# Dense rows of the first top layer as one stacked fp32r product

### What does this kernel compute?

```python
e = stack([tbl_m[ids[:, m]] for m in range(40)], axis=1)      # [1024, 40, 16]
x = e
for k in (k0, k1, k2):                                        # 128 outputs each
    x = einsum('bhd,bmd,ohm->bod', x, e, k)
    outputs.append(sum(x, axis=-1))
z = concatenate(outputs, axis=1)                              # [1024, 384]
h = concatenate([z, dense_ctx], axis=1)                       # dense_ctx: [1024, 16]
h = maximum(h @ W_top1 + b_top1, 0)                           # W_top1: [400, 512]
h = maximum(h @ W_top2 + b_top2, 0)                           # [512, 256]
y = h @ W_top3                                                # [256, 1]
```

### Which lines change?

The dense product becomes one fp32r product. The 16 weight rows stand three times on the partitions (at 0, 32 and 64), as do the 16 dense columns; ScalarE rounds both to fp32r, and VectorE replaces the third copy of the weights and the second copy of the columns by what the rounding dropped. One contraction then sums high x high, high x low and low x high. The weights are made once, at slot 17 of group 8; the columns once per quarter, at the same slot or, for the last quarter, behind the last group. The raw weights land in `h1`, which is free until then.

```diff
-        w1_sb, w1d_sb = sb("w1_sb", [O, 3, H1]), sb("w1d_sb", [128, H1])
+        w1_sb = sb("w1_sb", [O, 3, H1])
+        w1d_parts = sb("w1d_parts", [128, H1], f32r)
-        dense_sb = sb("dense_sb", [128, QB])
+        dense_sb, dense_parts = sb("dense_sb", [128, QB]), sb("dense_parts", [128, QB], f32r)
+        w1d_raw = h1[:, 0:2, :].rearrange("p o b -> p (o b)")
+        DENSE_AT = 0, 32, 64
+        LATE = 9
...
+            def load_dense(q):
+                if q > 0:
+                    sp.wait_ge(dense_hi_ready, q)
+                    sp.wait_ge(dense_lo_ready, q)
+                for at in DENSE_AT:
+                    sp.dma_start(dense_sb[at:at + F_DENSE, :], dense_t[:, q * QB:(q + 1) * QB]
+                                 ).then_inc(dense_loaded, 16)
...
-            sp.dma_start(w1d_sb[0:F_DENSE, :], w1_dense).then_inc(late_loaded, 16)
+            for at in DENSE_AT:
+                sp.dma_start(w1d_raw[at:at + F_DENSE], w1_dense).then_inc(late_loaded, 16)
...
                 if g > 0 and g % QG == 0:
-                    wait_taken(sp, ("h1", g // QG - 1, NH1 - 1))
-                    sp.dma_start(dense_sb[0:F_DENSE, :], dense_t[:, g // QG * QB:(g // QG + 1) * QB]
-                                 ).then_inc(dense_loaded, 16)
+                    load_dense(g // QG)
...
             def open_h1(q, o):
                 f, hp = slice(o * 128, (o + 1) * 128), bank_of(("h1", q, o))[:, 0:QB]
                 wait_bank(("h1", q, o))
-                pe.wait_ge(dense_loaded, q * 16 + 16)
                 nc.tensor.matmul(hp, w1_sb[:, 0, f], z0[:, q * QB:(q + 1) * QB], start=True, stop=False)
-                nc.tensor.matmul(hp, w1d_sb[:, f], dense_sb[:, :], start=False, stop=False)
+                pe.wait_ge(w1d_lo_ready, 1)
+                pe.wait_ge(dense_lo_ready, q + 1)
+                nc.tensor.matmul(hp, w1d_parts[:, f], dense_parts[:, :], start=False, stop=False)
...
+            def round_w1d():
+                act.wait_ge(late_loaded, LATE * 16)
+                nc.scalar.activation(w1d_parts[:, :], w1d_raw, ACT.Copy).then_inc(w1d_hi_ready, 1)
+
+            def round_dense(q):
+                act.wait_ge(dense_loaded, (q + 1) * len(DENSE_AT) * 16)
+                if q > 0:
+                    act.wait_ge(made, PLACE["h1", q - 1, NH1 - 1] + 1)
+                nc.scalar.activation(dense_parts[:, :], dense_sb[:, :], ACT.Copy).then_inc(dense_hi_ready, 1)
...
                     for what in top_after(g, s):
+                        if what == ("z2", 0, 0):
+                            round_w1d()
+                        if what[0] == "z2":
+                            round_dense(what[1])
                         take_top(*what)
...
             for g in range(NG):
                 group(g)
+            round_dense(NQ - 1)
             keep_gram(NG - 1, 2)
...
+            def low_w1d():
+                dve.wait_ge(w1d_hi_ready, 1)
+                n = slice(DENSE_AT[2], DENSE_AT[2] + F_DENSE)
+                nc.vector.tensor_tensor(w1d_parts[n], w1d_raw[n], w1d_parts[n].bitcast(f32), ALU.subtract
+                                        ).then_inc(w1d_lo_ready, 1)
+
+            def low_dense(q):
+                dve.wait_ge(dense_hi_ready, q + 1)
+                n = slice(DENSE_AT[1], DENSE_AT[1] + F_DENSE)
+                nc.vector.tensor_tensor(dense_parts[n], dense_sb[n], dense_parts[n].bitcast(f32), ALU.subtract
+                                        ).then_inc(dense_lo_ready, 1)
...
             for g in range(NG):
                 group(g)
+            low_dense(NQ - 1)
             sum_tile(NG - 1, NT - 1)
             low_x2(NG - 1, NT - 1)
```

More of the change, by code:

```diff
@@ L240, in cin_tower @@
         gram_made, gram_kept = sem("gram_made"), sem("gram_kept")
+        w1d_hi_ready, w1d_lo_ready = sem("w1d_hi_ready"), sem("w1d_lo_ready")
+        dense_hi_ready, dense_lo_ready = sem("dense_hi_ready"), sem("dense_lo_ready")
         STORES = LP + WRAP // LM
+        DENSE_AT = 0, 32, 64
+        LATE = 9
         def dmas(g, n):
@@ L338, in _ @@
             sp.dma_start(b2_sb[:, :], b2).then_inc(late_loaded, 16)
-            sp.dma_start(dense_sb[0:F_DENSE, :], dense_t[:, 0:QB]).then_inc(dense_loaded, 16)
+            load_dense(0)
             sp.wait_ge(blocks_set, 2)
@@ L507, in group @@
                             if q == 0:
-                                pe.wait_ge(late_loaded, 7 * 16)
+                                pe.wait_ge(late_loaded, LATE * 16)
                             third_layer(q)
@@ L604, in take_top @@
                 if kind == "h1":
+                    act.wait_ge(w1d_lo_ready, 1)
                     nc.scalar.activation(h1[:, o, :], ps[:, 0:QB], ACT.Relu, bias=b1_sb[:, o:o + 1]
@@ L653, in _ @@
             keep_gram(NG - 1, 3)
-            act.wait_ge(late_loaded, 7 * 16)
             take_top("z2", NQ - 1, 0)
@@ L760, in group @@
                         sum_x1(g + 1)
+                    for kind, q, o in top_after(g, s):
+                        if kind == "z2":
+                            if q == 0:
+                                low_w1d()
+                            low_dense(q)
+            def low_w1d():
[8 more added lines that the diff above has]
+                                        ).then_inc(dense_lo_ready, 1)
             nc.vector.memset(xq[:, 1], 0.0).then_inc(zeroed, 1)
-            nc.vector.memset(w1d_sb[:, :], 0.0).then_inc(zeroed, 1)
+            nc.vector.memset(w1d_raw, 0.0).then_inc(zeroed, 1)
             nc.vector.memset(dense_sb[:, :], 0.0).then_inc(zeroed, 1)
```

### What did one profiled run look like?

One profiled execution on the slowest core, in us unless ns is written; L12 is line 12 of the kernel. 1 busy time (PEld: TensorE's weight loads), 2 busy tenths in 40 slices (PEclk: granted clock), 3 DMA queues, 4 the chain that ended last, 5 costly groups with the idle time before them and its releaser, 6 DMA issues.

```text
span 1278.8 us, 21895 instructions
## 1 busy us (share of the span) xinstructions
PE 1236.6 (97%) x5424; PEld 1003.2 (78%) x5424; DVE 1063.1 (83%) x2890; ACT 1073.6 (84%) x3715; POOL 983.6 (77%) x868
## 2 busy tenths in 40 slices
PE   0889999999999999999999999999999999999999
PEld 0678887888887888888888888888888788888877
DVE  5779999999739999999946999999992799999970
ACT  2679999999749999999947999999993899999991
POOL 7568888898827888888853888888882688888570
PEclk9999999999999999999999999999999999999999
DMA  5632222222302333322212122232230232222100
GB/s 164 209 88 73 68 50 65 59 75 74 77 5 73 77 77 77 77 75 71 58 31 72 37 61 67 74 76 77 77 77 6 72 77 76 74 68 54 35 6 1
DMA packets 174911, 86.49 MB, mean 68 GB/s; under 512 B 138111, under 2 KB 143295, under 8 KB 174528
## 3 DMA queue, kind: packets, MB, share of 16 engines
q1 hardware_dynamic: 164544, 82.46, 23.4%
q0 software_dynamic: 10240, 2.64, 2.4%
HBM read 75.85 MB, written 3.94 MB: 62 GB/s over the span
## 4 chain that ended last, share of the span: by engine, by line
PE 93%; SPq 2%; POOL 2%; DMA 1%; issue 1%; ACT 1%; DVE 0%; DVEq 0%; ACTq 0%; POOLq 0%
PE y_ps L436 23%; PE y_ps L440 23%; PE y_ps L437 22%; PE y_ps L461 4%; PE x_ps L424 4%; PE x_ps L425 4%; PE x_ps L427 4%; POOL rows L375 2%; PE gram_ps L452 2%; PE gram_ps L454 1%; PE gram_ps L453 1%; PE pair_ps L461 1%; PE y_ps L481 1%; SPq L304 1%; PE y_ps L468 1%
## 5 line engine op out<-in xcount | busy, mean ns | idle before, releaser
L574 ACT ACTIVATE sums<-y_ps,x0t 128x128 f32<-128x128 f32 x3072 | 860.3, 418 | 35.3 <-PE y_ps L440 25.1
L393 POOL TENSOR_TENSOR sums<-sums 128x512 f32<-128x512 f32 x512 | 667.2, 1303 | 197.5 <-ACT sums L574 174.7
L711 DVE SCALAR_TENSOR_TENSOR sums<-y_ps,x0t,sums 128x128 f32<-128x128 f32 x2048 | 574.4, 344 | 88.2 <-PE y_ps L440 60.5
L436 PE MATMUL y_ps<-k_hi,x_hi 128*128 128x512 f32 x1280 | 516.0, 403 | 4.5 <-ACT sums L574 3.4
L440 PE MATMUL y_ps<-k_hi,x_lo 128*128 128x512 f32 x1280 | 506.1, 395 | 0.0
L437 PE MATMUL y_ps<-k_lo,x_hi 128*128 128x512 f32 x1280 | 505.0, 395 | 0.0
L375 POOL DMA_INDIRECT rows<-in_tables,idx x320 | 312.0, 975 | 59.3 <-issue 50.6
L436 PEld LDWEIGHTS y_ps<-k_hi,x_hi 128*128 128x128 f32 x1280 | 241.3, 189 | 72.2 <-ACT sums L574 10.8
L440 PEld LDWEIGHTS y_ps<-k_hi,x_lo 128*128 128x128 f32 x1280 | 241.1, 188 | 56.8 <-DVE x_lo L696 0.4
L437 PEld LDWEIGHTS y_ps<-k_lo,x_hi 128*128 128x128 f32 x1280 | 242.0, 189 | 47.6
L681 DVE TENSOR_TENSOR pair_lo<-pair_ps,pair_hi 120x512 fp32r<-120x512 f32 x217 | 148.1, 682 | 58.1 <-PE x_ps L427 47.7
(11 more groups left out here) (58 smaller groups left out, 624.9 us busy)
## 6 DMA issues: line engine op xcount, KB each, us to landing
pair_hi<-x_rows SPq DMA_DIRECT2D x224, 240.0 KB
xa<-x_rows SPq DMA_DIRECT2D x32, 240.0 KB
rows<-in_tables,idx POOLq DMA_INDIRECT x320
blocks<-x0t_parts SPq DMA_DIRECT2D x256, 20.0 KB
x_rows<-rows SPq DMA_DIRECT2D x192, 20.0 KB, 1.7
gram<-in_k_t SPq DMA_DIRECT2D x1, 2560.0 KB, 11.3
k_sb<-in_k_t SPq DMA_DIRECT2D x1, 2560.0 KB, 9.4
xq<-x_rows SPq DMA_DIRECT2D x128, 16.0 KB
```

What stands on the lines that cost most here:

```text
L393: nc.gpsimd.tensor_tensor(total, total, more, ALU.add).then_inc(terms_added, 1)
L436: nc.tensor.matmul(ps[:, :], x1_hi[:, g % 2, n], k1_hi[:, k], start=True, stop=False)
L574: ins = nc.scalar.activation(term(j, place(s), r), y[:, o], ACT.Copy, scale=x0t[:, g % 2, j, m:m + 1])
L711: ins = nc.vector.scalar_tensor_tensor(term(j, 0, r), y[:, o], x0t[:, g % 2, j, m:m + 1], term(j, 0, r), ALU.mult, ALU.add)
```

### How fast was the old version?

| what | value |
|---|---|
| time, median of 3 runs | 1280.4 us |
| the profiled execution: its own time / its span | 1280.65 us / 1278.8 us |
| TensorE busy | 1236.6 us (97%) |
| ScalarE / VectorE / GpSimd busy | 1073.6 (84%) / 1063.1 (83%) / 983.6 us (77%) |
| chain that ended last, TensorE's share | 93% |
| third-layer products of quarter 0 | 17.43 us (342.79 to 360.2) |
| VectorE idle in quarter 0's third layer, before its next operation | 15.91 us |
| dense products (L469), records, mean record | 32, 379 ns |
| granted TensorE clock over the span | 0.997 |

### What was predicted before the run?

The prediction took TensorE to bound the kernel where the change acts: 1280.4 us less 3.6 for twelve inner-stage products and 0.6 in the tail, nothing charged for added work, gave 1276.2 us, range 1273.8 to 1279.0.

### What happened to the run time?

Run time went up by 0.54%.

The changed kernel takes 1287.17 us (median of 5 runs, 1286.65 to 1288.02), the kernel before 1279.14 us beside it: a ratio of 1.0054, 95% interval 1.0043 to 1.0066. It is slower, by 7 to 8 us. The ratio compares all the runs and need not be that of the two medians. The profiled execution took 1287.14 us, its span is 1285.3 us.

The account below looks back on a forecast made before the run.

Parts of the forecast that it names:

- TensorE sets the time where the change acts: Inner top stages: almost the whole chain of waits is TensorE; ScalarE idles 14.74 us there, waiting for third-layer products.
- Each dense product gets 0.28 to 0.31 us cheaper, 3.4 to 3.7 us for twelve: Inner stages: one fp32r record at about 0.12 us, at most 0.15, replaces two records taking 0.43 us per dense product.
- In the tail 0.6 us of the 1.2 us count, as TensorE would then wait for x_lo: Tail, last four dense products: 1.2 us saved, but x_lo ends at 1249.11 and the Gram product starts at 1249.73.
- The roundings and subtractions fall into the 14.74 us in which ScalarE is idle: Inner stages: ScalarE's rounding (about 0.4 us) and VectorE's subtraction (about 0.3 us) per quarter fit the idle time, charged nothing.
- the two new waits of TensorE: Between the z0 and the dense product: charged nothing, named only as something that might land on the path.
- The subtraction costs about 0.3 us: VectorE, once per quarter, plus one for the weights: about 0.3 us each, hidden in idle time.
- The additional small loads cost nothing: Additional small loads: issued long before they are needed, so charged nothing.
- The strongest way to end slower: fp32r pass gains nothing; roundings, subtractions or new waits land on the path: 4 x 0.7 plus about 1 us, 1284 us; slower 0.05.
- The other half of that case: Dense product: the fp32r pass between two fp32 passes gains nothing; part of the 1284 us case, slower 0.05.

### Why was the prediction wrong?

The main cause of the slowdown: VectorE's two new subtractions stand in its program behind an operation that waits for the third layer. They were therefore made after the third layer's 17 us, of which VectorE is idle for 15.9, and not in them. TensorE waited 2.66, 1.95 and 1.95 us for them in the three inner top stages. In each profile of the changed kernel the granted clock fell to 1.2 GHz behind one or two of these waits, for another 1.5 to 1.6 us each. So the three stages together took 5.0 us more than in the kernel before in one profile and 6.6 us more in another, where 3.6 us less were predicted.

With nothing but the subtractions moved ahead of that operation, the kernel took 1278.5 us against 1280.8 us before (ratio 0.9983), where the unmoved one stood at 1.0054 and 1.0053 of the kernel before. The three stages then took 186.8 us: 8.9 us less than in the changed kernel's first profile and 10.4 us less than in its second.

Step by step:

- *TensorE sets the time where the change acts.* Right: each stage's time moved with TensorE's work and waits, and the sixteen cheaper products did shorten the kernel once nothing else was in their way.
- *Each dense product gets 0.28 to 0.31 us cheaper, 3.4 to 3.7 us for twelve.* Right, a little low. With the subtractions out of the way the product is 0.12 us on the chain, where it was 0.43 us, and each inner stage of four products is 1.28 us shorter, 3.8 us for twelve.
- *In the tail 0.6 us of the 1.2 us count, as TensorE would then wait for x_lo.* Right. The last Gram product comes 0.15 us behind x_lo where it came 0.62 us behind it, and from ScalarE's last copy of `xa` to the store of the result 94.86 us pass instead of 95.47 us. The subtraction there ends at 1254.30 us and the sum starts at 1254.36 us, so it fitted into VectorE's gap with little to spare.
- *The roundings and subtractions fall into the 14.74 us in which ScalarE is idle.* This is the step that failed: the two new waits of TensorE were put at nothing. It holds for ScalarE, whose row was read; its roundings were done at 348.80 us. The subtractions are VectorE's, and for them the prediction took ScalarE's gap. What ends VectorE's own gap was not looked at. In the kernel before:

```profile
361.65 0.69 DVE L681 TENSOR_TENSOR pair_lo<-pair_ps,pair_hi 120x512 fp32r<-120x512 f32 x1 [15.91 <-PE x_ps L427]
```

The gap of 15.91 us ends with a first-layer product (L427) that TensorE makes behind the third layer. The operation that waits for it, `low_pair` of slot 17, stands in VectorE's program ahead of the new calls. Each engine works through its program in order, so the gap was usable only by work that stands ahead of `low_pair`; in the changed kernel the first subtraction starts at 364.83 us, right behind it, 16 us after its inputs were ready.

- *The subtraction costs about 0.3 us.* Wrong where it mattered: 16 x 256 took 1.47 us in the second and third stage, and 16 x 512 took 1.74 us in the first, while GpSimd was adding (last section). At the 0.41 us that it took alone, the later two waits would have been about 1.1 us shorter; that is worked out, not run.
- *The additional small loads cost nothing.* Not quite, by about 1 us; the exact cost is open. They stand on SyncE's queue ahead of the first block loads, for which TensorE waits once at the start. Twelve such loads in the kernel before cost 3.2 to 3.5 us; four cost 0.8 us in a run whose interval holds zero.

The strongest way to end slower, the new work on TensorE's path, was named rightly, but priced at 1284 us without the clock and held to be a 5% case. The kernel took 1287.2 us. The other half of that case, that the product gains nothing between two fp32 products, did not occur.

With the subtractions moved and all small loads put behind the first blocks, the kernel took 1276.3 us (ratio 0.9968), where 1276.2 us was predicted. The gain from cheaper products is real, and the place of the subtractions hid it. The predicted gain was 4.2 us, the measured one is 4.1 us by the ratio and 4.6 us by the medians. That they agree so closely is partly luck: this kernel also moves two loads that the kernel before had at the start, which the prediction did not have in mind.

What stays open is the start. Twelve products in the stages (3.8 us) and the tail (0.6 us) should bring the kernel with only the subtractions moved to 1276.4 us, and its median is 1278.5 us. The loads' cost of about 1 us covers half of the 2.1 us between. The profiles cannot divide the rest: the time at which ScalarE makes its copy for group 2 lies between 85.99 and 88.30 us in eight profiles, and not in the order of the loads. It was 86.25 and 88.30 us for the same changed kernel, 88.30 us with twelve more loads than before, and 87.90 us with all six moved.

### What carries over to other kernels?

Before new work is charged to an engine's idle time, look at what ends that idle time and at which instruction stands there: only work ahead of it in the program can use the gap. Of two engines that share new work, read both gaps. A wait of 1.95 us on TensorE made a stage 2.2 us longer than without it where the clock stayed up and 3.8 us longer where it fell behind the wait. A small subtraction that took 0.41 us alone took up to 1.47 us beside a GpSimd addition, so its price is read where its neighbours will be, and not from a quiet place. And before a cost is read from one pair of profiles, the same distance is taken in a second profile of the same kernel: here the start alone differed by 2 us.

### What did the hardware show that was not expected?

**A VectorE operation with two inputs in SBUF was held until GpSimd's addition ended.** Timelines: the changed kernel, second stage, with an operation of VectorE that reads PSUM and SBUF above it, then the kernel with the moved subtractions.

```profile
646.69 1.31 POOL L410 TENSOR_TENSOR sums<-sums 128x512 f32<-128x512 f32 x1
...
647.55 0.68 DVE L714 TENSOR_TENSOR pair_lo<-pair_ps,pair_hi 120x512 fp32r<-120x512 f32 x1
...
673.44 1.26 POOL L410 TENSOR_TENSOR sums<-sums 128x512 f32<-128x512 f32 x1 [12.20 <-ACT sums L592]
673.51 1.47 DVE L809 TENSOR_TENSOR dense_parts<-dense_sb,dense_parts 16x256 fp32r<-16x256 f32 x1
```

```profile
652.41 1.28 POOL L410 TENSOR_TENSOR sums<-sums 128x512 f32<-128x512 f32 x1
652.92 1.05 DVE L809 TENSOR_TENSOR dense_parts<-dense_sb,dense_parts 16x256 fp32r<-16x256 f32 x1
```

The subtraction of 256 columns ends 0.28 us after the addition in both (674.98 after 674.70, 653.97 after 653.69), whenever it started. In all fifteen such overlaps in the profiles of the changed kernel and its variants it is 0.27 to 0.29 us, with lengths of 0.96 to 1.48 us. The one of 512 columns ends 0.54 us after it (366.57 after 366.03). Out of the additions' way, 256 columns took 0.41 us. `pair_lo`, which has one input in PSUM, ends 0.23 us after an addition that it overlaps (648.23 after 648.00) and takes its usual 0.68 us. The Trainium skill, "GPSIMD Engine Reference", section Specifications, says that GpSimd shares its SBUF interfaces with VectorE and that they contend where a VectorE instruction has two SBUF inputs; by that rule, the traces agree. That the addition holds the subtraction is read from these times; no kernel was run that differs in this alone.

**The clock fell behind a wait of about 2 us in some executions and not in others.** In one profile of the changed kernel the half clock followed the third stage's wait, in the other the first and the second stage's, and so it did in the profile with only the small loads moved: five falls behind nine waits. The length of the wait alone does not decide it: the wait of 2.66 us in the first profile was not followed by a fall, one of 1.95 us was. The granted clock is 0.50 of full speed from 985 to 987 us in the first profile, and 1.00 from 988 us on. The Trainium skill, "TensorE: Matmul & The Clock Gate", section What's actually happening, has a gate that sets the array's clock by how busy it has been, with the levels 1.2 and 2.4 GHz; the granted clock of 0.50 and 1.00 agrees with these two levels.
